# A state-space stage and an attention stage in one program block, with the weight splits moved between them

## The diff under test

Both stages now stand in one program block, each engine running from one into the other. The state-space sums use the PSUM banks of the attention stage, two buffers a half where there were four. The three weight splits are made between the last copies out on ScalarE and at the end of the state-space work on VectorE. The loads of H are cut in two by token tile: tile 0 (128 tokens of all batches) is issued once the first half of the chunks is stored, tile 1 at the end; each in three transfers (batch 0, batch 1, batches 2 to 7). The tensors of powers are cut in two halves.

```diff
+FIRST_BATCHES = ((0, 1), (1, 2), (2, B))
...
-            for k in range(NCHUNK):
-                sp.wait_ge(evac, 2 * (k + 1))
-                for j in range(2):
-                    h0 = channel(k, j)
-                    dst = scratch[h0:h0 + HC].rearrange("(g j) c (a b) -> (j c a) g b", j=4, b=NB)
-                    sp.dma_start(dst, k_out[:, k % 2, j, :].rearrange("p (g b) -> p g b", b=NB)).then_inc(stored[k % 2], 16)
-            for q in range(2):
-                sp.wait_ge(stored[q], 16 * NCHUNK)
-            sp.wait_ge(raw_loaded, 16)
-            sp.wait_ge(txt_loaded, 16)
+            tiles = H[:].rearrange("p (b t) d -> p b t d", t=TB)
+            half = NCHUNK // 2
+            for t in range(2):
+                for k in range(t * half, (t + 1) * half):
+                    sp.wait_ge(evac, 2 * (k + 1))
+                    for j in range(2):
+                        h0 = channel(k, j)
+                        dst = scratch[h0:h0 + HC].rearrange("(g j) c (a b) -> (j c a) g b", j=4, b=NB)
+                        sp.dma_start(dst, k_out[:, k % 2, j, :].rearrange("p (g b) -> p g b", b=NB)).then_inc(stored[k % 2], 16)
+                for q in range(2):
+                    sp.wait_ge(stored[q], 16 * half * (t + 1))
+                for (b, c), loaded in zip(FIRST_BATCHES, per["h_tile"][t]):
+                    sp.dma_start(tiles[:, b:c, t, :], scratch[t * P:(t + 1) * P, b:c, :]).then_inc(loaded, 16)
...
+            between(0)
             evacuate(NCHUNK - 2)
+            between(1)
             evacuate(NCHUNK - 1)
+            between(2)
...
-                if k >= 4:
-                    pe.wait_ge(evac, 2 * (k - 3))
+                if k >= 2:
+                    pe.wait_ge(evac, 2 * (k - 1))
...
-            for b in range(B):
-                sp.dma_start(H[:, b * TB:b * TB + TB - 1, :], scratch.rearrange("(t p) b d -> b p t d", p=P)[b])\
-                    .then_inc(h_loaded if b else h_first, 16)
...
             def stats_x(b):
-                if b == 1:
-                    dve.wait_ge(h_loaded, 16 * (B - 1))
-                statistics(1, HIGH, [Ht(b, j) for j in range(TB)])
+                if b == 0:
+                    dve.wait_ge(per["txt_loaded"], 16)
+                for j in (0, 2, 1):
+                    if j < 2 and b < len(FIRST_BATCHES):
+                        dve.wait_ge(per["h_tile"][j][b], 16)
+                    V.bn_stats(st[1][:, HIGH.start + j, :], Ht(b, j)).then_inc(stats_b, 1)
+                kept[1] += TB
...
-                if j == 1:
-                    weights_low(3, w2, w2_raw)
...
-                if j == 0:
-                    weights_low(2, w1, w1_raw)
...
-            dve.wait_ge(h_first, 16)
+            weights_low(1, ret_w, ret_raw)
+            weights_low(2, w1, w1_raw)
+            weights_low(3, w2, w2_raw)
             stats_x(0)
             chain_b(-1, HIGH)
-            weights_low(1, ret_w, ret_raw)
...
+        def between_sums(n):
+
+            act = A
+            if n == 0:
+                act.dma_start(cols[:, 0:4, :], io["cols"]).then_inc(consts[2], 16)
+                act.dma_start(b1[:], io["b1"]).then_inc(consts[3], 16)
+                act.wait_ge(per["ident_made"], 2)
+                A.activation(primer[:], ident[0:1, 0:1], ACT.Gelu_apprx_tanh)
+                act.wait_ge(per["raw_loaded"], 16)
+                A.activation(ret_w[0][:], ret_raw, ACT.Copy).then_inc(w_high, 1)
+                act.wait_ge(per["rights"], 4 * GROUPS)
+                A.activation(w1[0][:], w1_raw, ACT.Copy).then_inc(w_high, 1)
+            elif n == 1:
+                A.activation(w2[0][:], w2_raw, ACT.Copy).then_inc(w_high, 1)
+            else:
+                act.dma_start(gate_w[:], io["gate_w"]).then_inc(consts[4], 16)
...
-                if j == 0:
-                    A.activation(w2[0][:], w2_raw, ACT.Copy).then_inc(w_high, 1)
...
-            A.activation(w1[0][:], w1_raw, ACT.Copy).then_inc(w_high, 1)
...
         @block.tensor
         def _(pe):
+            ssm["tensor"](pe)
             att["tensor"](pe, moe["tensor"](pe))
```

More of the change, by code:

```diff
@@ L62, with state_space @@
 assert XT * XP == HALF and 2 * HALF == CAP
-def ssm_phase(nc, io, scratch, per, xs, eo):
+def state_space(nc, io, scratch, per, xs, eo, sem, ps):
     with ExitStack() as ctx:
         sb = lambda name, shape, dt=F32: ctx.enter_context(nc.sbuf_tensor(name, shape, dt))
[L73 to L76, removed]
+        l4 = [sb(f"l4_{j}", [P, 2, GH, B, NA]) for j in range(4)]
+        k_out = sb("k_out", [P, 2, 2, HC * NB // 4])
         c_in = sb("c_in", [P, 2, HP, B])
[L78 to L85, removed]
+        pw_re, pw_im = [], []
+        pw_re.append(sb("pw_re0", [P, HP // 2, NB]))
+        pw_im.append(sb("pw_im0", [P, HP // 2, NB]))
+        dt_bc, inv_a, a_im, u, v, s1, s2 = (sb(name, [P, HP]) for name in ("dt_bc", "inv_a", "a_im", "u", "v", "s1", "s2"))
+        pw_re.append(sb("pw_re1", [P, HP // 2, NB]))
+        pw_im.append(sb("pw_im1", [P, HP // 2, NB]))
+        s3, s4 = sb("s3", [P, HP]), sb("s4", [P, HP])
+        g_re = sb("g_re", [P, HP, NA])
+        gn_re = sb("gn_re", [P, HP, NA])
+        gn_im = sb("gn_im", [P, HP, NA])
+        tv = [sb(f"tv{j}", [P, HP * 4]) for j in range(4)]
+        sq8_re = sb("sq8_re", [P, HP, 4])
+        sq8_im = sb("sq8_im", [P, HP, 4])
+        sq_re = sb("sq_re", [P, GH * NB // 4])
+        sq_im = sb("sq_im", [P, GH * NB // 4])
         w_re = sb("w_re", [P, 3, HP])
@@ L91, in ssm_phase @@
         zt_im = sb("zt_im", [P, 8, HP])
[L92 to L102, removed]
+        sums_of = lambda half, k: ps["blocks"][:, 2 * half + k % 2, 0:HC * NB // 4]
         ident, raw, H = per["ident"], per["raw"], per["H"]
         zero = H[:].rearrange("p t d -> p (t d)")[:, 0:ZERO_W]
-        raw_loaded, zero_made, zeroed = sem("raw_loaded"), sem("zero_made"), sem("zeroed")
-        ident_made, ones_made = sem("ident_made"), sem("ones_made")
+        raw_loaded, zero_made, zeroed = per["raw_loaded"], sem("zero_made"), sem("zeroed")
+        ident_made, ones_made = per["ident_made"], sem("ones_made")
         dt_loaded, inv_loaded, im_loaded = sem("dt_loaded"), sem("inv_loaded"), sem("im_loaded")
-        b_loaded, c_loaded, txt_loaded = sem("b_loaded"), sem("c_loaded"), sem("txt_loaded")
+        b_loaded, c_loaded, txt_loaded = sem("b_loaded"), sem("c_loaded"), per["txt_loaded"]
         exps, b_powers, g_made = sem("exps"), sem("b_powers"), sem("g_made")
@@ L114, in ssm_phase @@
         dve_c = sem("dve_chain")
[L115 to L118, removed]
+        lefts, rights = sem("lefts"), per["rights"]
+        summed, evac = sem("summed"), per["evac"]
+        stored = per["k_stored"]
         V, A = nc.vector, nc.scalar
@@ L122, in group, with powers @@
             return slice(g * GH, (g + 1) * GH)
+        def powers(g):
+            return slice(g % 2 * GH, (g % 2 + 1) * GH)
         def channel(k, j):
@@ L133, in quarters, with sync @@
                                  src[64 * half:64 * half + 64, 64 * j:64 * j + 64]).then_inc(done, 16)
-        @block.sync
-        def _(sp):
+        def sync(sp):
             for j in range(2):
@@ L160, in _, with scalar @@
                 .then_inc(txt_loaded, 16)
-            for k in range(NCHUNK):
-                sp.wait_ge(evac, 2 * (k + 1))
-                for j in range(2):
-                    h0 = channel(k, j)
-                    dst = scratch[h0:h0 + HC].rearrange("(g j) c (a b) -> (j c a) g b", j=4, b=NB)
-                    sp.dma_start(dst, k_out[:, k % 2, j, :].rearrange("p (g b) -> p g b", b=NB)).then_inc(stored[k % 2], 16)
-            for q in range(2):
-                sp.wait_ge(stored[q], 16 * NCHUNK)
-            sp.wait_ge(raw_loaded, 16)
-            sp.wait_ge(txt_loaded, 16)
-        @block.scalar
-        def _(act):
+            tiles = H[:].rearrange("p (b t) d -> p b t d", t=TB)
[11 more added lines that the diff above has]
+                    sp.dma_start(tiles[:, b:c, t, :], scratch[t * P:(t + 1) * P, b:c, :]).then_inc(loaded, 16)
+        def scalar(act, between):
             quarters(act, inv_a, io["inv_a"], inv_loaded)
@@ L180, in _, with low_powers @@
             act.wait_ge(eighth, 1)
-            for x, z in ((pw_re, zt_re), (pw_im, zt_im)):
-                A.activation(x[:, :, 1:9], z[:].rearrange("p k h -> p h k"), ACT.Copy).then_inc(low_made, 1)
+            def low_powers(part):
+                for x, z in ((pw_re, zt_re), (pw_im, zt_im)):
+                    A.activation(x[part][:, :, 1:9], z[:, :, part * HP // 2:(part + 1) * HP // 2].rearrange("p k h -> p h k"), ACT.Copy)\
+                        .then_inc(low_made, 1)
+            low_powers(0)
             for z, sq in ((zt_re, sq8_re), (zt_im, sq8_im)):
                 A.activation(sq[:], z[:, 4:8, :].rearrange("p k h -> p h k"), ACT.Square).then_inc(squared8, 1)
+            low_powers(1)
             act.wait_ge(b_powers, 1)
@@ L194, in squares @@
```

(79 more changed lines are left out.)

## The program it belongs to

```python
# 1. state space: 64 complex states per (channel, token row), 256 steps
dtA = A * dt[:, None]
dA = (1.0 + dtA / 2) / (1.0 - dtA / 2)
V = jnp.exp(jnp.log(dA)[:, :, None] * jnp.arange(L))
K = 2.0 * jnp.einsum('chn,hnl->chl', C * B[None], V).real
h = jnp.concatenate([K, txt], axis=1)
# 2. retention and feed-forward, on x = layernorm(h)
sig = sigmoid(x @ W_ret + b_ret)
ret = scan of xi = 0.5 * sig_t + 0.5 * carry
h1 = layernorm(x + ret) * ln1_scale + ln1_bias
out = layernorm(h1 + gelu(h1 @ W1 + b1) @ W2 + b2) * ln2_scale + ln2_bias
h = h + out
# 3. h = h + experts(layernorm(h)): top 2 of 8 experts, and a shared expert
```

## The kernel as it stood

| | us |
|---|---|
| median of 3 runs | 618.64 |
| profiled execution, its own time | 615.68 |
| its span in the profile | 613.7 |
| PE busy | 480.4 (78%) |
| DVE busy | 431.2 (70%) |
| ACT busy | 299.4 (49%) |
| POOL busy | 144.5 (24%) |
| chain that ended last: PE | 61% |
| chain that ended last: DVE | 10% |

### Its profile

One profiled execution on the slowest core, in us unless ns is written; L12 is line 12 of the kernel. 1 busy time (PEld: TensorE's weight loads), 2 busy tenths in 40 slices (PEclk: granted clock), 3 DMA queues, 4 the chain that ended last, 5 costly groups with the idle time before them and its releaser, 6 DMA issues.

```text
span 613.7 us, 11880 instructions
## 1 busy us (share of the span) xinstructions
PE 480.4 (78%) x4596; PEld 456.1 (74%) x4596; DVE 431.2 (70%) x1106; ACT 299.4 (49%) x537; POOL 144.5 (24%) x169
## 2 busy tenths in 40 slices
PE   0024451447999999999997899999999999999960
PEld 0024441347999999999997789999899999998960
DVE  4999972566789888797789747554766556664477
ACT  1611212544687787687794654742443433442510
POOL 1000001100000000000000772770055556655300
PEclk9999999958999999999997979999999999999995
DMA  5997315315020130320001220329326655521484
GB/s 138 416 418 278 93 40 139 72 23 170 11 27 12 17 26 2 27 27 2 0 1 53 91 107 31 109 97 219 93 60 164 167 160 152 124 57 29 173 337 149
DMA packets 39315, 66.13 MB, mean 108 GB/s; under 512 B 14061, under 2 KB 31089, under 8 KB 39009
## 3 DMA queue, kind: packets, MB, share of 16 engines
q1 hardware_dynamic: 29616, 49.29, 25.2%
q0 software_dynamic: 8576, 16.01, 11.3%
q10 hardware_dynamic: 1072, 0.15, 0.1%
HBM read 32.69 MB, written 34.44 MB: 109 GB/s over the span
## 4 chain that ended last, share of the span: by engine, by line
PE 61%; DVE 10%; ACT 4%; issue 4%; POOL 2%; DMA 2%; DVEq 0%; POOLq 0%; ACTq 0%; SPq 0%
PE blocks L934 7%; PE blocks L936 6%; PE blocks L935 6%; PE blocks L1678 6%; PE blocks L1680 6%; PE blocks L1679 6%; PE rows L1703 4%; PE rows L1705 4%; PE rows L1704 3%; DVE H L1473 3%; POOL expert_rows L1217 2%; PE turn L1730 2%; PE turn L923 2%; PE rows L929 2%; PE turn L934 1%
## 5 line engine op out<-in xcount | busy, mean ns | idle before, releaser
L1398 POOL DMA_INDIRECT expert_out<-y_out,out_row x64 | 73.6, 1150 | 73.0 <-ACT y_out L1601 58.0
L372 PE MATMUL psK<-pw_re,l 64*32 64x64 f32 x896 | 26.5, 310 | 64.3 <-DVE pw_im L319 38.5
L1217 POOL DMA_INDIRECT expert_rows<-ring,slot_in x48 | 50.1, 1045 | 93.1 <-DVEq L731 68.6
L372 PEld LDWEIGHTS psK<-pw_re,l 64*32 64x32 f32 x896 | 18.1, 140 | 66.8 <-issue 66.8
L1579 ACT ACTIVATE silu_g<-blocks 128x384 f32<-128x384 f32 (+1 forms) x64 | 33.9, 530 | 69.1 <-PE blocks L1680 69.1
L1678 PE MATMUL blocks<-job_x_hi,ex_w 128*128 128x480 f32 x128 | 49.9, 390 | 0.0
L1680 PE MATMUL blocks<-job_x_hi,ex_w 128*128 128x480 f32 x128 | 48.9, 382 | 0.0
L1679 PE MATMUL blocks<-job_x_lo,ex_w 128*128 128x480 f32 x128 | 48.6, 380 | 0.0
L934 PE MATMUL blocks<-h_hi,w 128*128 128x384 f32 x128 | 44.5, 348 | 5.1 <-DVE w L591 4.6
L1678 PE MATMUL blocks<-job_x_hi,sh_w 128*128 128x384 f32 x128 | 45.3, 354 | 2.9 <-DVE act_a L1428 2.8
L549 POOL DMA_DIRECT2D H<-in_ln_bias x8 | 10.5, 1313 | 156.4 <-ACT xn L765 156.4
(11 more groups left out here) (234 smaller groups left out, 1492.8 us busy)
## 6 DMA issues: line engine op xcount, KB each, us to landing
expert_rows<-H SPq DMA_DIRECT2D x10, 816.0 KB, 18.5
xin<-expert_rows SPq DMA_DIRECT2D x16, 510.0 KB, 6.8
raw<-in_ex_w SPq DMA_DIRECT2D x8, 768.0 KB, 8.5
expert_out<-H SPq DMA_DIRECT2D x7, 816.0 KB, 22.8
H<-in_ln_bias POOLq DMA_DIRECT2D x8, 384.0 KB, 7.4
out<-H SPq DMA_DIRECT2D x8, 384.0 KB, 2.5
raw<-in_raw_w SPq DMA_DIRECT2D x1, 2304.0 KB, 10.1
raw<-expert_out SPq DMA_DIRECT2D x3, 768.0 KB, 8.6
```

The source lines that it names most:

```text
L372: mm = pe.matmul(psK[32 * j:32 * j + 32, half, k % 4, g * NB:(g + 1) * NB], l4[o][r, slot, col].rearrange("p c a -> p (c a)"), (pw_re, pw_ ...
L1217: G.indirect_dma_start(out=xs[:, :], out_offset=bass.IndirectOffsetOnAxis(ap=slot_in[:, k, b * TB + t:b * TB + t + 1], axis=0), in_=z_stag ...
L1398: G.indirect_dma_start(out=eo[:, :], out_offset=bass.IndirectOffsetOnAxis(ap=out_row[:, e, h * XT + t:h * XT + t + 1], axis=0), in_=y_out[ ...
```

## A guess before measuring

The prediction took a serial chain from last sums to the feed-forward's first block, not TensorE's throughput, as the bound. It summed 0.5 + 4.2 + 1.3 = 6.0 us, giving 612.6 us, range 609.8 to 616.2.

## Measured

New time over old: 0.9879, so faster.

The changed kernel takes 610.73 us (median of 4 runs, 610.51 to 610.96) against 618.25 us for the kernel before, run again beside it (median of 4, 617.14 to 619.2). The ratio is 0.9879 with a 95% interval of 0.9861 to 0.9897, which is 6.4 to 8.6 us of 618.25. The profiled execution took 610.96 us, with a span of 608.9 us; before it was 615.68 us with a span of 613.7 us.

What follows compares the result with a forecast made beforehand.

Steps and rivals of the forecast that it cites:

- The stall of 4.2 us: Step 1, before TensorE's third hidden block: with W2 split beforehand, 4.2 of the 4.5 us standing still goes.
- The clock behind the stall, 1.3 us: Matmuls behind TensorE's gap: without it the granted clock, 0.53 for 3.3 us, should stay up, worth 1.3 us.
- The entry to attention, a net gain of 0.5 us: Boundary from last sums to first retention product: shorter store, load and statistics, less ScalarE's delay, net 0.5 us gained.
- 0.3 for the joined block: Between last copy out and issue of the loads, 3.05 us: joining the blocks gains 0.3 us.
- 0.7 for fewer statistics behind the load: First statistics of attention: 1.08 us for three tiles shrink to one tile behind the last load, 0.7 us less.
- 0.5 for a smaller load: First batch at attention's start: loading one tile instead of two may give 0.5 us.
- 1 us by which ScalarE's early splits would delay the last copy out: End of state-space stage: ScalarE splits W1 and W2 between last copies, reaching the last one about 1 us late.
- The way to the other side: Strongest case for a slower kernel: late copy, slowed loads and refilled gap together, about 620.5 us; slower given 0.04.
- ScalarE's splits would hold up the last copy by 2 us: Part of the slower case, end of state-space stage: ScalarE's splits delay the last copy out by 2 us or more.
- the next weights would slow the first loads of H: Part of the slower case, attention's start: early load of the next 3 MB of weights slows H's first loads.
- the stall would be refilled by other waits: Part of the slower case, step 1: TensorE's gap is only refilled by waits for the scan and gelu.
- the gain would be kept: From the stall to 175 us TensorE is busy 28.69 of 29.50 us, so early gains should be kept.

## Review

### Why the prediction was right, and where it was not

**What was measured.** The kernel went from 618.25 to 610.73 us. The main cause is that TensorE no longer stands still for the low part of W2 in step 1. With nothing but that one VectorE instruction (2.28 us) moved, in the kernel before, to a place where VectorE was waiting anyway, the kernel took 611.1 us against 617.23; with the changed kernel and only that instruction put back, it took 616.71. That wait cost twice, 4.0 us as a wait and 1.5 us as slow matmuls behind it; the joined block and the early loads changed the time by less than the runs scatter.

**The stall of 4.2 us: right.** The prediction said that TensorE would wait for the first gelu in place of W2. It does: the wait before the third hidden block is 4.59 us before and 0.19 us after. Counted from the start of step 1's retention product to the third hidden block, four traces with the stall (three of the kernel before, and the changed kernel with that instruction put back) have 10.58, 10.80, 10.46 and 11.38 us (mean 10.81), four without it 6.36, 7.29, 7.03 and 6.44 us (mean 6.78): 4.0 us.

**The clock behind the stall, 1.3 us: right.** The 15 matmuls from the third hidden block to the turning of the rows took 4.13, 4.25, 4.06 and 4.27 us behind the stall, and 2.71, 2.70, 2.69 and 2.71 us without it: 1.5 us. After 4.5 us of standing still the profile of the kernel before shows a mean granted clock of 0.53 over 3.3 us, for most of it the level of 1.2 GHz, and 0.30 us a matmul; without the gap TensorE keeps the 2.4 GHz it had reached in the hidden blocks before (a matmul every 0.17 to 0.18 us). The Trainium skill (TensorE: Matmul & The Clock Gate, Part 1: The HAM clock gate) states that the clock is halved by default and activity releases it; by that rule the idle gap costs time twice, once as a wait and once as slow matmuls, and the traces agree, 4.0 and 1.5 us.

**The entry to attention, a net gain of 0.5 us: nearly nothing was gained, because two larger terms cancelled, and that the net was close is luck.** The prediction took 1.5 us of gains (0.3 for the joined block, 0.7 for fewer statistics behind the load, 0.5 for a smaller load) against 1 us by which ScalarE's early splits would delay the last copy out.

The gains are there, and larger. From the start of the last copy out to the first retention product the time fell from 16.65 to 14.41 us, by 2.24 us: 0.57 from the copy to the issue of the load (3.82 to 3.25), 1.02 from there to the last statistics (3.49 to 2.47), 0.65 from there to the product (9.34 to 8.69). This is clear of the scatter: all four traces with two blocks have 16.53 to 16.65 us, all three with the joined block and the halfway load 14.41 to 14.45.

The loss is there too, but it has another cause. The last copy out was late by 2.49 us (99.09 against 96.60). With two blocks it begins 0.89 us after the last burst of sums in all four traces, and 0.90 to 1.14 us after it in the four traces with the early splits. So ScalarE's splits cost 0.25 us at most and not 1 us, although the split of W2 ends just as the copy begins: ScalarE had itself started late, behind the copy of an earlier chunk whose sums were late too (90.95 us against 88.88). The step that failed is that a load placed halfway would cost nothing there. The 1 MB load of tile 0, issued from 77.9 us on, helps to fill the transfer engines until 84.5 us (DMA share 1.08 from 83.1 to 84.5), the 16 KB packet of instructions for the next burst of sums starts 3.1 us after the burst before it and not 1.2 to 1.4, and the gap between the two bursts is 3.3 us. With the load moved to the end the gap is 1.6 us and the last burst of sums starts 2.38 us earlier, at 95.76. Over all traces it starts at 96.9 to 98.4 us with the halfway load (three, mean 97.8) and at 95.4 to 96.8 us without (five, mean 96.0), so the load costs some 1.8 us.

So 2.24 us gained and 2.49 us lost leave the first product at 113.50 against 113.25 us. Over all traces it starts at 112.9 to 114.3 us with two blocks (four, mean 113.6) and at 112.5 to 113.7 us with the joined block and the halfway load (three, mean 113.2): no net gain that is clear of the scatter.

The Trainium skill (Runtime: NRT & Kernel Launch, Instruction fetch mechanics) says that instructions come in blocks of 16 KiB, 256 of them, and that the cost of crossing into the next is mostly hidden. The first agrees with the traces: the packets of the instruction queue have 16 KB, and from 43 to 96 us each stands ahead of a burst, mostly of some 128 matmuls and as many weight loads. The second does not hold in this stage, as 1.4 to 2.2 us stand between most bursts, and 3.3 us with the load in the way.

**The way to the other side.** The prediction feared that ScalarE's splits would hold up the last copy by 2 us, that the next weights would slow the first loads of H, and that the stall would be refilled by other waits. The copy was indeed that late, but not for this cause; the load that the first statistics wait for took 2.45 us where it had taken 3.47; and the wait left at the place of the stall is 0.19 us.

**What the sum left out.** Between the two retention products the changed kernel took 0.68 us longer than the kernel before (19.07 against 18.39 us) with the same work: six transposes took 0.88 us in the trace of the kernel before and 1.54 us in that of the changed one, as at the two levels of the clock. Across all eight traces this stretch is 18.39 to 19.07 us whatever the kernel (18.39, 19.07 and 18.39 us in three traces of the kernel before), so it belongs to the execution and not to the change. It is why the two traces differ by 4.8 us only: in this pair the stall was worth 4.22 us (10.58 less 6.36) and the clock behind it 1.42 (4.13 less 2.71), and less 0.25 at the entry and 0.68 here that is 4.71 us, the lead at the turning of the rows.

**Size.** The prediction of 612.6 us (6.0 us less) was 1.9 us above the measured 610.73. The stall and the clock gave 5.5 us, as predicted, in traces; the medians moved by 7.5 us in one comparison and 6.5 us in the other, and by 6.1 us with the one instruction moved alone. Two more traces of the kernel before show that the first one was early by 0.4 to 0.9 us. What the untraced executions of the kernel before lose beyond that, 1 to 2 us, stays open.

**Does it hold to the end?** The prediction said that the gain would be kept, with TensorE busy 28.69 of 29.50 us behind the point. It is: 4.71 us ahead at the turning of the rows in step 1, 4.89 us ahead at 322 us and at the first output rows.

### What to carry to other kernels

Ask of each preparation that an engine makes in mid-pipeline who waits for it: here 2.3 us of VectorE work cost 4 us of TensorE standing still and 1.5 us of slow matmuls behind it, and moving one call by a few lines gave all that a large restructuring gave. Before restructuring, look for idle time of the same engine a few rows earlier in the timeline. A transfer moved into a "free" stretch is not free if an engine there already works from one packet of instructions to the next; here the price, some 1.8 us, stood in the profile as a longer "issue" gap and not as a wait.
